# Second feeds of a five-stage transformer kernel: normalisation and row scaling as ScalarE activations, order laid anew

**Trace summary.** The page is one execution under the profiler, slowest core; times in us unless marked ns, Lnnn a source line. Parts: engine busy times, 40 slices in busy tenths (PEclk is TensorE's granted clock), DMA queues, the critical chain, the costliest instruction groups (busy, mean ns, idle before and its releaser), DMA issues.

```text
span 566.3 us, 15006 instructions
## 1 busy us (share of the span) xinstructions
PE 511.6 (90%) x5639; PEld 369.0 (65%) x5644; DVE 430.8 (76%) x1070; ACT 442.7 (78%) x1174; POOL 390.1 (69%) x239
## 2 busy tenths in 40 slices
PE   6979999999999999999999999999999997877722
PEld 4557576786678677677667758757866784644602
DVE  3879999878786675774746888666886889788787
ACT  3366787989978899988699898798789967935823
POOL 2001579898999989988879899999869265324221
PEclk9999999999999999999999999999999999986955
DMA  8900011001100210200110200020002000000000
GB/s 295 423 8 10 16 38 27 22 3 39 29 2 2 52 47 2 66 2 2 32 37 1 67 1 3 20 59 22 3 19 60 21 21 2 1 19 1 2 19 20
DMA packets 12952, 21.47 MB, mean 38 GB/s; under 512 B 1488, under 2 KB 7504, under 8 KB 12752
## 3 DMA queue, kind: packets, MB, share of 16 engines
q1 hardware_dynamic: 12448, 20.25, 12.0%
q10 hardware_dynamic: 432, 0.25, 0.2%
HBM read 12.11 MB, written 1.05 MB: 23 GB/s over the span
## 4 chain that ended last, share of the span: by engine, by line
PE 73%; ACT 15%; DVE 7%; issue 3%; POOL 1%; DMA 1%; ACTq 0%; DVEq 0%; POOLq 0%
PE ps L843 10%; PE ps L937 6%; PE ps L901 6%; PE ps L912 5%; PE ps L756 5%; PE ps L890 5%; PE ps L771 5%; PE ps L704 5%; PE ps L871 4%; PE ps L856 4%; PE ps L883 4%; PE ps L944 3%; PE ps L716 2%; ACT probsT L1022 2%; PE ps L865 2%
## 5 line engine op out<-in xcount | busy, mean ns | idle before, releaser
L626 POOL TENSOR_TENSOR inv_norm<-guarded,minus_half 128x16 f32<-128x16 f32 x32 | 93.2, 2913 | 4.2 <-DVE guarded L1400 4.2
L1089 ACT ACTIVATE probs_l<-ps,neg_max_l 128x128 f32<-128x128 f32 x256 | 90.7, 389 | 6.2 <-DVE neg_max_l L1407 6.0
L630 POOL TENSOR_TENSOR rot_a<-rot_a,rot_b 128x1024 f32<-128x1024 f32 x32 | 75.7, 2364 | 0.0
L642 POOL TENSOR_TENSOR probs_l<-probs_l,row_sum_l 128x1024 f32<-128x1024 f32 x32 | 60.6, 1896 | 19.7 <-DVE row_sum_l L1415 19.6
L843 PE MATMUL ps<-w_qkv,hT_l 128*128 128x512 f32 x128 | 65.5, 606 | 0.0
L1391 DVE TENSOR_TENSOR rot_a<-ps,rot 128x512 f32<-128x512 f32 x64 | 43.8, 685 | 28.4 <-ACT squares L1072 27.4
L635 POOL TENSOR_TENSOR rot_a<-rot_a,inv_norm 128x1024 f32<-128x1024 f32 x32 | 60.9, 1902 | 2.2
L1089 ACT ACTIVATION_READ_ACCUMULATOR probs_l<-ps,neg_max_l 128x1 f32 x256 | 58.6, 229 | 0.0
L1407 DVE TENSOR_REDUCE neg_max_l<-ps 128x4 f32<-128x512 f32 x64 | 42.1, 683 | 21.0 <-PE ps L871 20.8
L1022 ACT ACTIVATE probsT<-ps 128x512 f32<-128x512 f32 (+1 forms) x96 | 46.7, 539 | 14.5 <-PE ps L756 14.3
L756 PE MATMUL ps<-ident,probs 128*128 128x128 f32 x320 | 49.4, 295 | 8.5 <-ACT probs L1003 8.5
(11 more groups left out here) (162 smaller groups left out, 1249.6 us busy)
## 6 DMA issues: line engine op xcount, KB each, us to landing
v_win<-v_win SPq DMA_DIRECT2D x56, 128.0 KB, 2.3
bias_t<-score_bias SPq DMA_DIRECT2D x1, 2464.0 KB, 17.0
layer_w<-layer SPq DMA_DIRECT2D x2, 900.0 KB, 10.7
w_qkv<-wqkv SPq DMA_DIRECT2D x2, 768.0 KB, 9.9
v_flat<-value_tables SPq DMA_DIRECT2D x4, 272.0 KB, 3.0
x_res<-x SPq DMA_DIRECT2D x4, 256.0 KB, 7.5
probs_l<-rot SPq DMA_DIRECT2D x1, 768.0 KB, 7.5
out<-x_res SPq DMA_DIRECT2D x3, 256.0 KB, 2.2
```

The lines of the kernel that those rows point to most:

```text
L626: g.tensor_tensor(inv_norm[:, t], guarded[:, t], minus_half, ALU.pow).then_inc(norms_inverted.sem, 1)
L630: g.tensor_tensor(rot_a[:, t], rot_a[:, t], rot_b[:, t % 2], ALU.add).then_inc(rot_added.sem, 1)
L642: g.tensor_tensor(w, w, row_sum_l[:, t].unsqueeze(2).to_broadcast([P, LH, P]), ALU.mult).then_inc(probs_ready.sem, 1)
L1089: last = a(probs_l[:, t % 2, tile(hd)], ps.bank(it, "S", t, half)[:, tile(c)], ACT.Exp, bias=neg_max_l[:, t, hd:hd + 1], accum_out=row_sum ...
```

**Old kernel.**

| | before |
|---|---|
| median of 3 runs | 570.77 us (568.08 to 570.9) |
| profiled execution: time / span | 568.24 / 566.3 us |
| TensorE busy | 511.6 us (90%) |
| ScalarE busy | 442.7 us (78%) |
| VectorE busy | 430.8 us (76%) |
| GpSimd busy | 390.1 us (69%) |
| mean granted TensorE clock | 0.964 |

**Reference program.**

```python
def rmsnorm(x):
    return x * jax.lax.rsqrt(jnp.mean(x * x, axis=-1, keepdims=True) + EPS)

def act_quant(x):
    scale = 127.0 / jnp.clip(jnp.max(jnp.abs(x), axis=-1, keepdims=True), 1e-05)
    q = jnp.clip(jnp.round(x * scale), -128.0, 127.0) / scale
    return x + jax.lax.stop_gradient(q - x)
...
def bitlinear(x, w, b):
    xq = act_quant(rmsnorm(x))
    wq = weight_quant(w)
    return jnp.einsum('bsd,fd->bsf', xq, wq) + b
h = bitlinear(x, w1, b1)
h = jax.nn.gelu(h, approximate=False)
return bitlinear(h, w2, b2)
...
x = x + _L0_xattn_ref(_layernorm(x, axis=-1), ctx_1024, ctx_1024, ...)
x = x + _L0_ffn_ref(_layernorm(x, axis=-1), ...)
x = x + _L1_xattn_ref(_layernorm(x, axis=-1), ctx_1024, ctx_1024, fside_1x16xSxS2_0, L1_xattn_w_out)
x = x + _L1_ffn_ref(_layernorm(x, axis=-1), L1_ffn_w1, L1_ffn_b1, L1_ffn_w2, L1_ffn_b2)
```

**Patch.** In the second feeds two elementwise steps move from VectorE to ScalarE: the layer norm of the input (x times the inverse root plus an offset, minus the mean times the inverse root, which GpSimd now multiplies out for these feeds too), and the scaling of the inner rows (a copy with one factor a row, the product of inverse root and integer scale, which VectorE forms in a small new tile, int_step). Rounding stays on VectorE. New semaphores tie the steps. The warm-up has 6 pairs of matmuls in place of 4. Four of the five order strings (all but the DMA queue's) and the string of PSUM banks are new; only the first line of one is shown.

```diff
@@ -131,7 +131,7 @@
 Warm = namedtuple("Warm", "item index count")
-WARM = [Warm(CROSS[0], 0, 4)]
+WARM = [Warm(CROSS[0], 0, 6)]
...
 ORDER = {
...
-        "X3 Z1 X2 P4 X1 P2 Z1 P6 U1 X1 P2 U1 P1 U1 P2 U1 Z1 X1 P4 F1 P1 F1 U1 P2 F1 P5 U2 P2 U1 P7 F1 P1 F1 U2 P3 U1 Z1 "
...
+        "X3 Z1 X3 P7 Z1 P3 U1 P2 U1 X1 P3 U1 P2 U1 P1 Z1 P1 F1 P1 F1 P3 U1 P2 U1 P1 U1 P2 F1 P2 U1 P5 X1 P1 F1 P2 F1 U2 "
...
@@ -372,6 +373,7 @@
         d_scale = sb("d_scale", [P, 2, 2, TILES])
         greatest = sb("greatest", [P, 2, TILES])
         mean_sq = sb("mean_sq", [P, TILES])
+        int_step = sb("int_step", [P, TILES])
 
 
         hT_l = sb("hT_l", [P, 2, S])
@@ -451,7 +453,8 @@
                     for k, feeds in second.items()}
 
         plus2_ready, intx_ready = feed_counter("plus2_ready", False), feed_counter("intx_ready", False)
-        hidden_ready, ssq_ready, int_ready = (feed_counter(n, True) for n in ("hidden_ready", "ssq_ready", "int_ready"))
+        hidden_ready, ssq_ready, scaled_ready, int_ready = (feed_counter(n, True) for n in ("hidden_ready", "ssq_ready", "scaled_ready", "int_ready"))
+        block2_in_ready, step_ready = feed_counter("block2_in_ready", False), feed_counter("step_ready", False)
         squares_used = counter("squares_used", proj, tiles)
         norms_guarded = counter("norms_guarded", proj, tiles)
         norms_inverted = counter("norms_inverted", proj, tiles)
@@ -580,12 +583,13 @@
             def feed_root(stream, feed, i):
                 some = slice(feed.tiles[0], feed.tiles[-1] + 1)
                 pool.wait_ge(*spread_ready[stream](feed, i))
-                if stream == "Z" and i == 0 and feed.item.index and before(feed.item).stage == "A":
-                    pool.wait_ge(*block_in_ready(before(feed.item)))
+                if stream == "Z" and i == 0 and feed.item.index:
+                    prev = FEED_STREAMS[stream][feed.item.index - 1]
+                    pool.wait_ge(*(block_in_ready(prev.item) if prev.item.stage == "A" else block2_in_ready[stream](prev, prev.tiles[0])))
                 power = g.tensor_tensor(root["Z"][:, i, some], spread["Z"][:, i, some], minus_half[:, some], ALU.pow)
-                if feed.item.stage == "A":
+                if i == 0:
                     step(power)
-                    power = g.tensor_tensor(offset["Z"], neg_mean["Z"], root["Z"][:, 0], ALU.mult)
+                    power = g.tensor_tensor(offset["Z"][:, some], neg_mean["Z"][:, some], root["Z"][:, 0, some], ALU.mult)
                 power.then_inc(root_ready[stream].sem, 1)
 
             def cross_units(it):
@@ -964,9 +968,9 @@
             act.dma_start(k_set, io["k_set"]).then_inc(k_in, 16)
             act.dma_start(q_set, io["q_set"]).then_inc(q_in, 16)
 
-            def normalise(name, rooted, dst, src):
+            def normalise(name, rooted, dst, src, some=tiles):
                 act.wait_ge(*rooted)
-                for t in tiles:
+                for t in some:
                     last = a(dst[:, t], src[:, t], ACT.Identity, scale=root[name][:, 0, t:t + 1], bias=offset[name][:, t:t + 1])
                 return last
 
@@ -1041,6 +1045,11 @@
                     normalise("Z", root_ready[stream](feed, 0), y[:, it.batch % RING], x[:, it.batch]).then_inc(block_in_ready.sem, 1)
                     yield
                 if it.stage == "C":
+                    prev = [f for f in second["Z"] if f.item.index < it.index]
+                    if prev:
+                        act.wait_ge(*int_ready["Z"](prev[-1], TILES - 1))
+                    normalise("Z", root_ready[stream](feed, 0), h_z, x[:, it.batch], some).then_inc(block2_in_ready[stream].sem, 1)
+                    yield
                     act.wait_ge(*ps.full(it, "zT", part))
                     cols = slice(some[0] * P, (some[-1] + 1) * P)
                     a(int_xT[:, cols], ps.bank(it, "zT", part).bitcast(BF16)[:, 0:len(some) * P], ACT.Copy).then_inc(ps.empty(it, "zT", part), 1)
@@ -1050,6 +1059,11 @@
                         a(hidden[:, t], hidden[:, t], ACT.Gelu).then_inc(hidden_ready[stream].sem, 1)
                         act.wait_ge(*hidden_ready[stream](feed, t))
                         a(int_T[:, t], hidden[:, t], ACT.Square, accum_out=mean_sq[:, t:t + 1]).then_inc(ssq_ready[stream].sem, 1)
+                        yield
+                    act.wait_ge(*step_ready[stream](feed, some[0]))
+                    for n in range(0, len(some), 2):
+                        for t in some[n:n + 2]:
+                            a(hidden[:, t], hidden[:, t], ACT.Copy, scale=int_step[:, t:t + 1]).then_inc(scaled_ready[stream].sem, 1)
                         yield
                     for t in some:
                         act.wait_ge(*ps.full(it, "GT", t))
@@ -1139,7 +1153,7 @@
                 steps[0] += 1
                 dve.wait_ge(dve_step, steps[0])
 
-            def statistics(name, signal, src, some=tiles, negate=True):
+            def statistics(name, signal, src, some=tiles):
                 stats, mv = small[name]
                 for t in some:
                     last = v.bn_stats(stats[:, t], src[:, t])
@@ -1148,17 +1162,8 @@
                     last = v.bn_aggr(mv[:, t], stats[:, t])
                 step(last)
                 cols = slice(some[0], some[-1] + 1)
-                if negate:
-                    v.tensor_scalar(neg_mean[name][:, cols], mv[:, cols, 0], -1.0, None, ALU.mult)
+                v.tensor_scalar(neg_mean[name][:, cols], mv[:, cols, 0], -1.0, None, ALU.mult)
                 v.tensor_scalar(spread[name][:, 0, cols], mv[:, cols, 1], LN_EPS, None, ALU.add).then_inc(signal.sem, 1)
-
-            def normalise(name, rooted, dst, src, some=tiles):
-                mv = small[name][1]
-                dve.wait_ge(*rooted)
-                for t in some:
-                    last = v.tensor_scalar(dst[:, t], src[:, t], mv[:, t, 0:1], root[name][:, 0, t:t + 1], ALU.subtract, ALU.mult)
-                return last
-
 
             def to_integers(dst, src, tmp, r, scale, some, signal, each, first=None):
                 first = some[0] if first is None else first
@@ -1313,18 +1318,19 @@
                 if it.index == 0:
                     yield from weight_units(it)
                 dve.wait_ge(*ps.drained(it, "Y", part))
-                if it.stage == "A" and it.index:
+                if stream == "Z" and it.index:
                     dve.wait_ge(*root_ready[stream](FEED_STREAMS[stream][it.index - 1], 0))
-                statistics("Z", spread_ready[stream], xb, some, negate=it.stage == "A")
+                statistics("Z", spread_ready[stream], xb, some)
                 yield
                 if it.stage == "A":
                     return
-                step(normalise("Z", root_ready[stream](feed, 0), h_z, xb, some))
+                dve.wait_ge(*root_ready[stream](feed, 0))
                 mv, r = small["Z"][1], root["Z"][:, 0, cols]
                 sq = spread["Z"][:, 1, cols]
                 step(v.tensor_tensor(sq, mv[:, cols, 1], r, ALU.mult))
                 step(v.tensor_tensor(sq, sq, r, ALU.mult))
                 v.tensor_scalar(sq, sq, LN_EPS, None, ALU.add).then_inc(spread_ready[stream].sem, 1)
+                dve.wait_ge(*block2_in_ready[stream](feed, some[0]))
                 step(v.tensor_reduce(greatest[:, 0, cols], h_z[:, cols], AX, ALU.max, apply_absolute_value=True))
                 yield
                 dve.wait_ge(*root_ready[stream](feed, 1))
@@ -1349,10 +1355,12 @@
                 yield
                 dve.wait_ge(*root_ready[stream](feed, 2))
                 r = root["Z"][:, 2]
-                scale = integer_scale(greatest[:, 1, cols], r[:, cols], 1, cols)
+                v.tensor_tensor(int_step[:, cols], integer_scale(greatest[:, 1, cols], r[:, cols], 1, cols), r[:, cols], ALU.mult).then_inc(step_ready[stream].sem, 1)
                 yield
                 for n in range(0, len(some), 2):
-                    to_integers(int_d, hidden, hidden, r, scale, some[n:n + 2], int_ready[stream].sem, True, some[0])
+                    for t in some[n:n + 2]:
+                        dve.wait_ge(*scaled_ready[stream](feed, t))
+                        v.tensor_scalar(int_d[:, t], hidden[:, t], ROUND, ROUND, ALU.add, ALU.subtract).then_inc(int_ready[stream].sem, 1)
                     yield
                 integer_step(1, cols)
                 dve.wait_ge(*ps.full(it, "Z", part))
```

**Outcome.** Change in run time: +0.53%.

The changed kernel takes 572.25 us in the median of 18 runs (569.33 to 574.79), the kernel before 568.3 us beside it (18 runs, 566.85 to 571.54): ratio 1.0053, 95% interval 1.0034 to 1.0073. It is slower by half a per cent. The range held the time; the direction was wrong. Medians here and in the experiments are over all executions, while the ratios leave out the few that took over 1.5% more than the fastest of their kernel (3 of 12 in experiment 1, 1 of 12 in experiment 4, 4 of 12 in experiment 5).

What follows compares the result with a forecast made beforehand. No one engine was taken to set the pace after 430 us, VectorE being busiest. About 1 us at the end, 0 to 0.4 us per feed and 1 us ahead of that summed to -2 us: 568.6 us, range 562 to 574.5.

Steps and rivals of the forecast that it cites:

- a freer VectorE, whose maxima GpSimd awaits: Ahead of the end of the kernel, VectorE has less work and GpSimd waits less for its maxima: one microsecond gained.
- added waits only for 150 to 250 us: From 150 to 250 us TensorE is busy 99.91 of 100 us; the new order can only add waits, no size given.
- The load moves rather than goes: After 430 us VectorE falls from 112.52 to about 102 us and ScalarE rises from 91.38 to about 108.
- The end gains about 1 us: In the last item, four ScalarE activations follow one another while VectorE makes the second scale: about 1 us less.
- A scaling on ScalarE costs 0.62 us: Each of 16 scalings of 128x512 moved to ScalarE takes about 0.62 us, 9.9 us together.
- ScalarE gains 18 us at most: ScalarE takes on 16 normalisations (8.0 us) and 16 scalings (9.9 us), 18 us at most.
- ScalarE delays evictions between 430 and 530 us: Strongest way to slower: ScalarE's 18 us delay evictions and exponentials, TensorE idles at lower clock, 574 us; slower had chance 0.23.

Runs made afterwards that it cites:

- experiment 1: The changed kernel with one swap in VectorE's order near 451 us, second pair of roundings ahead of the reciprocal: 569.69 us, ratio to before 1.0005.
- experiment 4: The changed kernel with the VectorE swap near 451 us and a swap in TensorE's order near 36 us: 570.58 us, ratio to before 1.0008.
- experiment 5: The changed kernel with only the swap in TensorE's order near 36 us, value product ahead of transposes: 572.97 us, ratio to before 1.0048.

**Why the prediction was wrong.**

The prediction said 568.6 us, about 2 us less than the 570.77 us measured before the change; beside each other the kernels took 568.3 us before and 572.25 us after, ratio 1.0053 (1.0034 to 1.0073). The 570.77 us was the median of three executions and stood 2.5 us above that of the 18 taken beside the changed kernel. That the range held the time was luck: a gain of 2 us was forecast and a loss of 4 came, and a range laid as wide about a base of 568.3 us would have ended at 572.0.

**Main cause.** In the new order of VectorE the second pair of roundings of the first integer FFN stands directly behind the reciprocal that starts GpSimd's product of the probabilities with the inverse row sums (128x1024, 1.97 us). One rounding of that pair took 2.12 us in place of 0.43 while GpSimd was in that product, TensorE waited 1.53 us for it, and in the profiled execution its granted clock was then at 0.50, so that 32 matmuls took 1.98 us in place of 1.15. With the two units of VectorE swapped and nothing else, every rounding took at most 0.43 us, the clock stayed at full there, and the kernel took 569.69 us, ratio 1.0005 (0.9976 to 1.0034). A second swap, in TensorE's order near 36 us, allows the same comparison once more: with it alone the kernel took 572.97 us, ratio 1.0048, with both swaps 570.58 us, ratio 1.0008. So the VectorE swap takes 2.6 and 2.4 us off the median. In the traces the hold costs 1.5 us, and 1.5 us more where the clock falls behind it (the stretch around it takes 29.5, 31.0 and 32.5 us).

The medians with the swap are still 1.4 and 1.6 us above those of the kernel before beside them (568.28 and 568.99); the ratios' intervals hold 1, so this rest may be noise, and its cause is open.

The Trainium skill, SBUF — State Buffer, section Who interferes with whom, states that VectorE in a 2-port perf mode, which tensor_scalar can enter, and GpSimd exclude each other from a shared pair of ports for the whole instruction, the later one waiting. By that rule the rounding waits for the end of the product; the trace agrees: its second rounding ran from about 452.1 to 454.2 us, the product from 451.97 to 453.94. With the old division of work in the new order the scaling multiply stood in that place and was held in its turn, 2.12 us at most.

Point by point:

- *Ahead of the end, a freer VectorE, whose maxima GpSimd awaits, gains one more microsecond; waits that the new order adds were put at nothing.* This is the step that failed. The forecast named added waits only for 150 to 250 us and treated the rest of the order as risk. In its place the runs showed a wait of VectorE for GpSimd near 452 us that the new order brings in; it costs 1.5 to 3.0 us in the traces and 2.4 to 2.6 us at the median. The new order string shows where: the rounding stands directly behind the reciprocal.
- *The load moves rather than goes.* Right: after 430 us VectorE 101.6 us (102 forecast), ScalarE 103.7 (108 forecast, so its rise of 12 us was put too high, at 17).
- *The end gains about 1 us, as four scalings follow one another on ScalarE while VectorE makes the second scale.* Right in size: from the last addition of a cross-attention's output to x to the end 26.89 us before, 25.79 after, 25.77 with the swap. The way there was only in part the one forecast: the four scalings did not follow one another. The first pair was done at 562.45 us, by when VectorE had the second maximum, and ScalarE then stood idle for 0.96 us until that scale was there. Timeline of the kernel after:

```profile
563.41 1.34 ACT L1066 ACTIVATE hidden<-hidden,int_step 128x512 f32<-128x512 f32 x2 [0.96 <-DVE int_step L1358]
```

- *A scaling on ScalarE costs 0.62 us, and ScalarE gains 18 us at most.* One scaling took longer, 0.74 us on average, against 0.62 for the Gelu of the same shape, whose scale is a constant. They overlap, so that the 16 kept ScalarE busy for 10.7 us (9.9 forecast) and the 16 normalisations for 6.7 (8.0 forecast): 17.4 together, so the sum held. The Trainium skill, ScalarE: Activation LUTs, section What ACT_TABLE_LOAD costs, gives about 93 ns for each operand read through a pointer; the trace agrees, with medians of 714 and 626 ns, so 88 ns.
- *ScalarE delays evictions between 430 and 530 us, and the time is 574 us.* This was named as the other side, and a part of it came: the stretch from the last local norm to the norm of the last item is 1.03 us longer (21.60 after, 20.57 before) and the next, to the last addition of a cross-attention's output, 0.58 us (44.96, 44.38). The chain of waits in the first of them runs through four scalings of 2.45 us that stand ahead of evictions on ScalarE. Those 1.6 us eat the 1.1 of the end. They are in the swapped kernel as well, so they are not what makes the changed kernel slower than before.

The kernel with the VectorE swap has a shorter profiled span than the kernel before (565.1 against 566.3 us). The gain lies ahead of the last local norm, which starts 1.68 us earlier; that it comes from the new order was not shown. It does not reach the median, since this kernel's executions spread from 565.96 to 575.76 us, the three with the mean clock at 0.970 under 567.1 and the two at 0.948 over 575. Where the clock falls in the longest ones no trace shows; this stays open. One place is known: in three of six traces of kernels with the new order, the changed kernel's among them, the clock fell to 0.50 near 40 us, which costs 1.3 to 1.6 us and has nothing to do with the rounding. An attempt to take away the idle stretch ahead of it lengthened that stretch from 1.83 to 2.87 us, so it says nothing on whether this fall makes the new order slower.

The two halves of the change can't be judged singly in this kernel: the new division of work in the old order, with ScalarE's new turns put in at the times of the operations they replace, took 579.25 us (1.0187), the old division in the new order 577.98 us (1.0177), both together 572.25.

**What to carry to other kernels.**

Where an order of instructions is laid anew, look at what stands on VectorE directly behind each operation that releases a long GpSimd operation. A tensor_scalar there can be held until it is over, and one swap of two units (here worth about 0.4%) avoids it. A maximum, or a product that reads PSUM, was not held there and may stand in that place. A hold costs time only if something waits for what is held, as TensorE did here. A maximum far above the median in a group of equal instructions, beside an overlap in the timeline, is how a hold shows; a mean of 529 against 424 ns is easily passed over. And a change of the division of work should be tried together with an order made for it, since each alone was 1.8 to 1.9% slower here.

**What was not expected of the hardware.**

- An instruction on one engine is timed by another's without any semaphore between them: 2.12 us for a rounding of 0.43 us, in all three traces of the kernels that have both the new division of work and the new order there; with the old division of work it was the multiply, 2.12 us as well. The kernel before has such holds too, where they cost less. Its timeline (the first instruction takes 0.23 us where it is not held):

```profile
515.63 1.31 DVE L1184 TENSOR_SCALAR q_step<-d_scale,w_step 128x4 f32<-128x4 f32 x1
515.66 1.26 POOL L618 TENSOR_TENSOR x_res<-x_res,second_w 128x512 f32<-128x512 f32 x1 [3.40 <-DVE int_x L1169]
```

- Which instructions are held: in the eight traces every VectorE instruction that took over 1.6 times the median of its group, and over 0.15 us more, overlapped a GpSimd operation, and all were of two kinds, tensor_scalar and a tensor_tensor with both inputs in SBUF. Maxima, statistics, reciprocals and operations that read PSUM kept their times beside the same operations of GpSimd (in the kernel before the maximum over 128x1232 took 1.44 us both with and without one).
- Behind the same idle stretch of TensorE (1.53 or 1.54 us) the clock fell to 0.50 in two executions and stayed at 1.00 in a third, with the 32 matmuls at 1.98, 1.77 and 1.15 us. Behind the idle stretch of 1.83 us near 37 us it fell in two traces and stayed up in two. The Trainium skill, TensorE: Matmul & The Clock Gate, section What's actually happening, states that the hardware's watch on activity runs freely and does not start with the kernel, which would make such a fall a matter of phase; these traces agree with that and don't prove it.
- A ScalarE copy with a factor a row costs 714 ns in the median at 128x512, 90 ns more than a Gelu without one.
